# Attention and a gated feed forward on one core: value products of two items issued together, one round of maxima moved

## What was changed

The value products of the first item of a pair (items 0 and 1, 2 and 3, ... of a group) are no longer issued at their own item but at the next, right before those of the second. The last item of a group, which has no second, is issued alone as before. The number of rounds that are done by the end of an item is one higher for items that are followed by the second of a pair, so one round moves from the second item to the first. All other functions stay; the bank turns follow from `rounds_by`.

```diff
 PARTS = 5
+SECOND = [(n - FIRST[ITEMS[n][0]]) % 2 == 1 for n in range(N)]
 
 
 def rounds_by(n):
 
     spans, at = divmod(n + 1, SPAN)
-    return min(NR, PRE + 7 * (n + LAG + 1), LEAD + sum(ROUNDS_IN) * spans + sum(ROUNDS_IN[:at]))
+    early = 1 if 0 <= n < N - 1 and SECOND[n + 1] else 0
+    return min(NR, PRE + 7 * (n + LAG + 1), LEAD + sum(ROUNDS_IN) * spans + sum(ROUNDS_IN[:at]) + early)
...
                     for r in rounds_at(n, 3):
                         maxima(r)
-                    if 0 <= n < N:
+                    if 0 <= n < N and SECOND[n]:
+                        weighted(n - 1)
+                    if 0 <= n < N and (SECOND[n] or n in GROUP_END):
                         weighted(n)
                     if n in GROUP_END:
                         denominators(n)
```

## What the kernel has to compute

```python
xn = _layernorm(x)                               # x: 2 x 2048 x 512, f32
# attention: 16 heads of 32, causal, over 2048 positions
Xn = layernorm(xn) * ln_g + ln_b
Q, K, V = split_heads(Xn @ Wq + bq), split_heads(Xn @ Wk + bk), split_heads(Xn @ Wv + bv)
scores = where(causal, Q @ K.T / sqrt(32), -inf)
A = softmax(scores, axis=-1)
s = (A @ V, heads joined) @ Wo + bo
# feed forward, hidden width 1280, weights made ternary
h = square(relu(xn @ ternarize(w_fc).T))
g = silu(h @ ternarize(w_proj).T)
out = x + s * g
```

## Baseline

| | before |
|---|---|
| median of 3 runs | 1717.83 us |
| the profiled execution: time, span | 1716.36 us, 1714.6 us |
| TensorE busy | 1609.1 us (94%) |
| VectorE busy | 1113.5 us (65%) |
| ScalarE busy | 929.2 us (54%) |
| GpSimd busy | 1079.9 us (63%) |
| value matmuls o_ps<-w,vq | 2560, 294.9 us |
| exponentials w<-st_ps | 1152, 571 ns each |
| maxima mx<-mx_ps | 752, 685 ns each |
| TensorE waits for GpSimd's s_tl | 6 times, 5.1 us in all |
| chain that ended last | PE 56%, POOL 16% |

### Profiler output for the unedited kernel

The page is one execution under the profiler, slowest core; times in us unless marked ns, Lnnn a source line. Parts: engine busy times, 40 slices in busy tenths (PEclk is TensorE's granted clock), DMA queues, the critical chain, the costliest instruction groups (busy, mean ns, idle before and its releaser), DMA issues.

```text
span 1714.6 us, 29864 instructions
## 1 busy us (share of the span) xinstructions
PE 1609.1 (94%) x10924; PEld 748.7 (44%) x10924; DVE 1113.5 (65%) x2429; ACT 929.2 (54%) x1917; POOL 1079.9 (63%) x585
## 2 busy tenths in 40 slices
PE   5599999776999999999999999999999999999986
PEld 5455555332444444444344444444444444343433
DVE  6644454255977877787787778677777777675122
ACT  3433333213666667576666757575666566564640
POOL 1132223103679488578948857895879587987956
PEclk9899999988999999999999999999999999999998
DMA  7144454517001210310121032105122322212225
GB/s 276 38 139 143 140 173 133 144 50 178 29 29 38 75 41 27 106 36 29 38 75 41 26 106 87 48 32 161 53 66 81 93 78 66 75 38 63 81 80 184
DMA packets 122436, 145.43 MB, mean 85 GB/s; under 512 B 11329, under 2 KB 88641, under 8 KB 122305
## 3 DMA queue, kind: packets, MB, share of 16 engines
q1 hardware_dynamic: 122304, 143.70, 27.6%
HBM read 85.73 MB, written 57.67 MB: 84 GB/s over the span
## 4 chain that ended last, share of the span: by engine, by line
PE 56%; POOL 16%; issue 2%; DVE 2%; DMA 1%; ACT 1%; SPq 0%; POOLq 0%; ACTq 0%
POOL acc L1242 13%; PE o_ps L1041 12%; PE mx_ps L370 11%; PE st_ps L1005 11%; PE ff_ps L1106 7%; PE ff_ps L1090 5%; PE mx_ps L1059 4%; PE mx_ps L1075 3%; PE st_ps L1008 2%; PE mx_ps L1055 1%; DVE mx L380 1%; POOL o L1253 1%; POOL y L1262 1%; POOL s_tl L1248 1%; DMA qc<-qk_split 1%
## 5 line engine op out<-in xcount | busy, mean ns | idle before, releaser
L1169 ACT ACTIVATE w<-st_ps 128x512 f32<-128x512 f32 (+1 forms) x1152 | 595.9, 571 | 400.8 <-PE st_ps L1005 220.8
L1242 POOL TENSOR_TENSOR acc<-acc,w 128x2048 f32<-128x2048 f32 x136 | 616.5, 4533 | 5.0
L380 DVE TENSOR_REDUCE mx<-mx_ps 128x1 f32<-128x512 f32 x752 | 502.7, 685 | 132.3 <-PE mx_ps L370 124.4
L370 PE MATMUL mx_ps<-kb,qc 96*128 96x512 f16 (+2 forms) x1232 | 422.0, 352 | 13.7 <-DMA qc<-qk_split 12.1
L1005 PE MATMUL st_ps<-qc,kb 98*128 98x512 f16 (+3 forms) x1280 | 354.4, 350 | 12.8 <-ACT w L1169 12.4
L1041 PE MATMUL o_ps<-w,vq 128*32 128x512 f32 (+3 forms) x2560 | 294.9, 542 | 0.0
L378 DVE CUSTOM_DVE_ANT_0 mx_ps<-mx_ps,mask_qk 128x128 f32<-128x128 f32 x480 | 235.8, 495 | 54.7 <-PE mx_ps L370 52.1
L1248 POOL TENSOR_TENSOR s_tl<-q,s_hd 128x256 f16<-128x256 f32 x160 | 107.4, 673 | 229.5 <-ACT s_hd L1198 229.4
L370 PEld LDWEIGHTS mx_ps<-kb,qc 96*128 96x128 f16 x1232 | 117.4, 97 | 223.5 <-DVE mx L380 68.7
L1005 PEld LDWEIGHTS st_ps<-qc,kb 98*128 98x128 f16 x1280 | 118.2, 98 | 166.7 <-ACT w L1169 97.1
L1090 PE MATMUL ff_ps<-xf,fc_T 128*128 128x256 f16 x1280 | 188.7, 272 | 0.0
(11 more groups left out here) (148 smaller groups left out, 1961.9 us busy)
## 6 DMA issues: line engine op xcount, KB each, us to landing
xin<-in_L_attn_X SPq DMA_DIRECT2D x8, 1024.0 KB, 6.5
qk_split<-qk_head SPq DMA_DIRECT2D x64, 128.0 KB
qk_split<-qk_tail SPq DMA_DIRECT2D x64, 128.0 KB
v_split<-v SPq DMA_DIRECT2D x32, 256.0 KB, 5.7
qc<-qk_split SPq DMA_DIRECT2D x32, 256.0 KB, 3.8
kb<-qk_split SPq DMA_DIRECT2D x8, 1024.0 KB, 8.7
vq<-v_split SPq DMA_DIRECT2D x16, 512.0 KB, 7.2
xf<-xf_split SPq DMA_DIRECT2D x16, 512.0 KB, 3.4
```

Source lines behind the costliest of these rows:

```text
L370: return nc.tensor.matmul(bank[:, 0:w], q[0:96, h, i * P:(i + 1) * P], k[0:96, h, 0:w], start=True, stop=True)
L380: return nc.vector.tensor_reduce(mx[:, k % 2, c, JT * h + i:JT * h + i + 1], bank[:, 0:w], AX.X, ALU.max)
L1169: nc.scalar.activation(w32[:, n % W_RING, h, 0:cols], st_ps[:, (HQ * n + h) % 3, 0:cols], ACT.Exp, scale=SCALE).then_inc(s_exp, 1)
L1242: nc.gpsimd.tensor_tensor(acc[:], first[:], w32[:, n % W_RING], ALU.add).then_inc(s_add, 1)
```

## Forecast, written ahead of the run

The prediction took TensorE to bound the kernel where the change acts: 1717.8 - 29 (boundaries) + 6 (GpSimd's chain) + 2 (output phase) + 1 (uneven pairs) = 1698 us, likeliest put at 1696 us, range 1686 to 1710 us.

## Timing with the edit

The edit cost 1.8% of the run time.

| | before | after |
|---|---|---|
| median | 1719.55 us (1716.17 to 1722.26, 4 runs) | 1752.10 us (1750.00 to 1752.61, 4 runs) |
| span of the profiled execution | 1714.6 us | 1750.6 us |

The ratio is 1.0184, with a 95% interval of 1.0164 to 1.0203: the change costs 32.6 us. The forecast was 1696 us, a gain.

What follows compares the result with a forecast made beforehand.

Steps and rivals of the forecast that it cites:

- TensorE, taken as the only limit: Where the change acts, TensorE is the limit: busy 397.21 us of the 400 us from 800 us on.
- The saving at the boundaries: Around value products: 0.09 us on the way in, 0.14 us out, 0.23 us a visit; 128 visits fewer save 29 us.
- GpSimd's stretch: Groups with eleven or more key tiles to sum: GpSimd's chain swallows four pairs' savings, 0.9 us, in seven quads: 6 us.
- another 2 us of lost savings on the output phase: Output phase: GpSimd also stands on the chain there, so it may lose 2 us.
- three banks should carry them over the 1.9 us of joined products, with perhaps 1 us lost in all: Uneven pairs: three banks keep ScalarE and VectorE going through the joined products; perhaps 1 us lost in all.
- the budget of a pair: Uneven pair: ScalarE's exponentials and squares and VectorE's nine maxima each need some 6.0 to 6.4 us of 7.3 us.
- The prediction's way to the other side: Joined products starve ScalarE and VectorE; TensorE waits 0.3 us a pair beyond the saving, 38 us, about 1727 us; slower 0.07.
- fills the short item: Uneven pair: the moved round fills the short item, counted as helping ScalarE and VectorE keep up; no separate size given.

## Afterwards

### Why the prediction was wrong

**The main cause.** TensorE, taken as the only limit, began to wait for the engines that empty its banks. The value products of the first item had given VectorE 1.00 us of time in each item; without them TensorE comes to the maxima early and finds all three banks taken, and the joined 1.85 us behind give VectorE nothing to do. With VectorE's reductions of the maxima halved, the changed kernel took 1723.4 instead of 1752.1 us, and what the change costs fell from 32.6 to 9.9 us. So some 23 us of the loss hang on the time of VectorE's rounds. The clock plays no part: from 800 to 1200 us the granted clock is 1.00 in both kernels. With ScalarE's exponentials and GpSimd's sums halved as well, the change was 12.3 us faster than its base (1692.9 against 1705.1 us). Relieving those two moved the effect by another 22 us; how much belongs to each wasn't measured apart, and a part of it may be savings that GpSimd's own pace had swallowed. The joined products also keep the tiles of weights in use longer, but that didn't hold ScalarE up: none of its exponentials waits for a value matmul in either trace.

**The saving at the boundaries: right in size.** The prediction took 0.23 us for each visit to the value products, 29 us for 128 visits. In the trace after, sixteen matmuls take 1.85 us from start to next start (907.58 to 909.43 us), where two visits of 1.00 us and a second way in of 0.09 us took 2.09 us before: 0.24 us. It was bought with time elsewhere. That all 29 us can be had isn't shown: with the three engines relieved 12.3 us arrived.

**GpSimd's stretch: right.** The prediction said that savings between the first sum of a long group and the second product of the feed forward are lost, since GpSimd's chain sets that time. TensorE waited for GpSimd there and was released at 1015.53 us after, and at 995.98 us before; the first sums began at 978.27 and 958.71 us. That is 37.26 us after and 37.27 us before. For the same reason the new waits in this stretch cost nothing. The prediction put another 2 us of lost savings on the output phase, also for GpSimd's sake. There a group of seven items with three pairs took 41.10 us both before (1622.26 to 1663.36) and after (1658.47 to 1699.57), so its pairs saved nothing either; the 2 us as a whole weren't measured apart. From the denominators of one group to those of the next in an earlier quad, in us ("joined alone" has the joined products without the moved round, "moved alone" the reverse):

| group with | before | after | joined alone | moved alone |
|---|---|---|---|---|
| 3 items | 14.13 | 15.46 | 14.30 | 14.60 |
| 7 items | 29.17 | 30.01 | 29.27 | 29.17 |
| 11 items | 45.14 | 47.14 | 45.96 | 45.70 |
| 15 items (GpSimd's stretch) | 61.62 | 62.04 | 62.48 | 61.40 |

The group in which GpSimd sets the pace for the first 37 us lost only 0.42 us, though it has seven of the sixteen pairs.

**The step that failed: "three banks should carry them over the 1.9 us of joined products, with perhaps 1 us lost in all".** By the prediction's own sum (29 us saved, 8 us of it lost to GpSimd) this term would have to be some 54 us instead of 1 us to give the measured 32.6 us; that is an estimate. Relieving the three engines took 32.6 + 12.3 = 45 us off what the change costs. Two errors lie in the step. First, the budget of a pair (nine maxima of 685 ns in 7.3 us) left out what else VectorE does: reciprocals of 0.94 us, four in a group, the copy of the sums (0.69 us) and the gate (0.68 us). Behind the denominators of a group VectorE worked without a gap from 884.29 to 894.48 us in the kernel before, 10 us in a row; it had no slack there, whatever its 65% over the span said. Second, slack was added up over the pair, although three banks hold only three rounds, some 2 us of VectorE's work. The prediction's way to the other side, joined products that starve both engines, named the mechanism and got a chance of 0.07. Its sum was wrong too: 0.3 us a pair beyond the saving is 38 us on top of 1717.8 us, 1756 us, where the text took the saving off once more and wrote 1727 us. Measured were 32.6 us over 128 pairs, 0.25 us a pair beyond the saving.

**The moved round, which the prediction counted as a help ("fills the short item"), did harm.** Moved alone it cost 5.1 us; joined products alone cost 15.0 us; both cost 32.6 us. The likely reason is that the item without value products gives VectorE the least time, and it got the extra round: TensorE's waits for maxima are 9.2 us with joined products alone and 20.2 us with both.

**ScalarE.** Its waits in TensorE's list rose from 12.4 to 18.9 us, and to 24.6 us once VectorE was relieved. All 12.4 us of before lie behind 1500 us; up to there these waits rose from nothing to 7.3 us. One kind, 0.66 us each in six of the eight quads, stands at an item without feed-forward matmuls. ScalarE's timeline of the kernel after there, and TensorE's:

```profile
960.14 0.63 ACT L1189 ACTIVATE o_hl<-o 128x512 f16<-128x512 f32 x1
960.66 0.69 ACT L1208 ACTIVATE g<-ff_ps,ffn_scale 128x512 f32<-128x512 f32 x1
961.24 1.64 ACT L1173 ACTIVATE w<-st_ps 128x384 f32<-128x384 f32 x4
```

```profile
961.79 0.34 PE L1007 MATMUL st_ps<-qc,kb 98*128 98x384 f16 x1 [0.66 <-ACT w L1173]
```

A copy and a tanh (1.10 us, 960.14 to 961.24) stand ahead of four exponentials, while the second item of the pair, early because the first was short, already wants a bank for its last scores.

The Trainium skill (Perfetto Trace Analysis, Optimizing Tensor Performance: Matmuls) says that matmul groups should rotate through different PSUM banks so that their evacuation overlaps the next group's matmuls. The traces agree, and show the condition on it: with three banks in rotation TensorE waited 0.7 us in all for VectorE's maxima before and 20.2 us after, only because the order of the same instructions changed.

### What to carry to other kernels

An engine that is busy for 397 of 400 us may still be only as fast, in places, as the engine that empties its banks; before work is moved out of an item, list everything that the consumer does in that very item, rare operations (reciprocals, copies, gates) too, and compare it with what the banks between the two can hold. Work that seems to be an overhead between two producers can be what paces them: two long visits in place of four short ones save the boundaries and lose the interleaving. If items are made uneven, the consumer's load shouldn't go to the short item: the round moved there raised the cost of the change from 15.0 to 32.6 us. The opposite move, to the long item, wasn't run.

### What was not expected of the hardware

TensorE's busy time hardly moved (1609.1 to 1612.6 us), although 128 boundaries fell away and the span grew by 36 us. The modelled end of a matmul lies some 0.16 us after the next could be issued (0.38 us shown for 512 columns that issue in 0.22 us), so a wait shorter than that shows as busy time, and each longer one is shown too small: in the trace after the round at 906.61 us could have been issued at 905.58 us (905.14 + 0.44, since the same four matmuls took from 904.48 to 904.92 us), 1.03 us earlier, while the trace gives 0.87 us. How long an item takes from start to start says more than the busy share.
